# One stage in place of two for the nodes without links

## The diff under test

`settle` and `pass_on` become one stage, `lone_chain`. A step has four slots: attention of quad n, then layer 1 of quad n-1, layer 2 of n-2, layer 3 of n-3. x and h of these quads stay in SBUF; x is not stored any more, h is stored for `link_layers` only. GpSimd gathers, scatters and looks up in the same stage and takes its offsets from the tables in place. The loops are written out. The weights are folded layer by layer, the first before the loop, the others at the end of the first two steps. `attend` clears four tiles with ScalarE, and the sort sends the program to its general path if node 0 is not among the linked quads' places.

```diff
+            then(V.tensor_scalar(tail[0:1, :], place[0:1, 0:1], pl.linked[0] * pl.QR - 0.5, None, ALU.is_gt))
...
-                if quad.q >= 4:
+                if quad.q < 4:
+                    pool.wait_ge(xo_clear, quad.q + 1)
+                else:
                     pool.wait_ge(x1_ready, quad.q - 3)
...
+            for j in range(4):
+                nothing = con["ident"][:, :].unsqueeze(1).to_broadcast([P, QT * D // P, P])
+                nc.scalar.activation(xo[j][:].rearrange("p t (a e) -> p (t a) e", e=P), nothing, ACT.Copy, scale=0.0).then_inc(xo_clear, 1)
...
-def settle(nc, pl, con, sgn, x, w, mask_embed, wl, wr, vectors, lw, x1_rows, h_rows):
...
+XR = 5
...
+class Chain:
+    def __init__(self, end):
+        self.end, self.steps, self.at, self.row = end, end + LAYERS, {}, []
+        layers = 0
+        for n in range(self.steps):
+            for k in range(LAYERS + 1):
+                if 0 <= n - k < end:
+                    s = Slot(n, k, len(self.row), layers)
+                    self.at[n, k] = s
+                    self.row.append(s)
+                    layers += k > 0
+    def turns(self, n):
+        for k in range(LAYERS + 1):
+            yield k, self.at.get((n, k)), self.at.get((n, k + 1) if k < LAYERS else (n + 1, 0))
...
+def lone_chain(nc, pl, con, sgn, x, w, mask_embed, wl, wr, vectors, lw, place_of, h_rows, out):
...
+        xs, x1 = ([sb(f"{n}{j}", [P, QT, D]) for j in range(XR)] for n in ("x", "x1_"))
+        h, hT = sb("h", [P, QT, D]), [sb(f"hT{j}", [P, 2, D]) for j in range(2)]
+        rows = [[sb(f"rows{k}_{j}", [P, QT, D]) for j in range(3)] for k in range(LAYERS)]
+        z = [sb(f"z{j}", [P, 2, D]) for j in range(2)]
+        hT_hi, hT_lo = ([[sb(f"{n}{u}{j}", [P, 2 * D], F32R) for j in range(2)] for u in range(2)] for n in ("hT_hi", "hT_lo"))
...
+            def gather(q):
+                if q >= XR:
+                    pool.wait_ge(done[0], 2 * (q - XR) + 2)
                 for t in range(QT):
+                    at = (Q0 + q) * QT + t
                     G.indirect_dma_start(
+                        out=xs[q % XR][:, t, :], out_offset=None, in_=x[:, :],
+                        in_offset=bass.IndirectOffsetOnAxis(ap=con["node"][:, at:at + 1], axis=0),
+                        bounds_check=n_bound, oob_is_err=False).then_inc(x_in[q % XR], 16)
+            def scatter(q):
+                pool.wait_ge(done[LAYERS], 2 * q + 2)
                 for t in range(QT):
+                    at = (Q0 + q) * QT + t
                     G.indirect_dma_start(
+                        out=out[:, :], out_offset=bass.IndirectOffsetOnAxis(ap=con["node"][:, at:at + 1], axis=0),
+                        in_=x1[q % XR][:, t, :], in_offset=None,
+                        bounds_check=n_bound, oob_is_err=False).then_inc(out_done[q % XR], 16)
...
+            for q in range(4):
+                gather(q)
+            G.memset(con["row_at"][:], pl.NP).then_inc(looks_clear, 1)
...
+            for n in range(NB + 4):
+                if n < LOOKS:
+                    look(n)
+                if n >= 4:
+                    scatter(n - 4)
+                if n + 4 < NB:
+                    gather(n + 4)
...
             def up(s, j):
                 if s.k == 0:
+                    pe.wait_ge(h_ready, s.q + 1)
+                elif s.k == 1:
+                    pe.wait_ge(h2_ready, s.q + 1)
                 else:
+                    pe.wait_ge(done[s.k - 1], 2 * s.q + 2)
+                past = chain.before(s, lambda o: True)
+                if past is not None and past.k:
+                    pe.wait_ge(lo_ready, 2 * past.m + j + 1)
+                elif past is not None:
+                    pe.wait_ge(hT_ready, 2 * past.q + j + 1)
+                mine = rows[s.k - 1][s.q3] if s.k else h
...
+            def bank_free(s, j):
+                past = chain.before(s, lambda o: o.u == s.u)
+                if past is not None:
+                    pe.wait_ge(done[past.k], 2 * past.q + j + 1)
...
             def dense(s, j):
+                if s.q == 0:
+                    pe.wait_ge(lw_ready, s.k)
+                pe.wait_ge(lo_ready, 2 * s.m + j + 1)
+                bank_free(s, j)
+                bank, own = ps_z[s.u][j], lw[s.k - 1]
+                nc.tensor.matmul(bank[:, :], con["ones_r"][:], own["b"][:].rearrange("r t d -> r (t d)"), start=True, stop=False)
                 for t in range(2):
                     region = bank[:, t * D:(t + 1) * D]
...
+            for j in range(2):
+                up(chain.row[0], j)
+            for n in range(chain.steps):
+                for k, s, ahead in chain.turns(n):
+                    for j in range(2):
+                        if ahead is not None:
+                            up(ahead, j)
+                        if s is not None and k:
+                            dense(s, j)
+                        elif s is not None:
+                            attended(s, j)
...
+            def normalize2(q, j):
+                if not 0 <= q < NB:
+                    return
+                if j == 0:
+                    act.wait_ge(norm2, q + 1)
+                    if q >= 3:
+                        act.wait_ge(stored[0][q % 3], 16 * (q // 3))
+                        act.wait_ge(done[1], 2 * q - 4)
+                for t in (2 * j, 2 * j + 1):
+                    ins = nc.scalar.activation(rows[0][q % 3][:, t, :], x1[q % XR][:, t, :], ACT.Relu,
+                                               bias=nmr2[:, q % 4, t:t + 1], scale=rstd2[:, q % 4, t:t + 1])
+                if j:
+                    ins.then_inc(h2_ready, 1)
+            def keep(s, j):
+                act.wait_ge(h_up, 2 * s.i + j + 1)
+                if s.k == 0:
+                    if s.q:
+                        act.wait_ge(z_up, 2 * chain.at[s.n - 1, 0].i + j + 1)
+                    nc.scalar.copy(hT[j][:].rearrange("p t d -> p (t d)"), ps_h[j][:, :]).then_inc(hT_ready, 1)
+                    return
+                past = chain.before(s, lambda o: o.k and o.u == s.u)
+                if past is not None:
+                    act.wait_ge(z_up, 2 * past.i + j + 1)
+                nc.scalar.copy(hT_hi[s.u][j][:], ps_h[j][:, :]).then_inc(hi_ready, 1)
...
+            for n in range(chain.steps):
+                for k, s, ahead in chain.turns(n):
+                    if ahead is not None:
+                        keep(ahead, 0)
+                    if k == 0:
+                        normalize(n + 1, 0)
+                    elif k == 3:
+                        normalize2(n, 1)
+                    if ahead is not None:
+                        keep(ahead, 1)
+                    if k == 1:
+                        normalize(n + 1, 1)
+                        deviation2(n)
+                    elif k == 2:
+                        normalize2(n, 0)
+                    elif k == 3:
+                        deviation(n + 2)
+                if n + 1 < LAYERS:
+                    take_root(n + 1)
+                    high_halves(n + 1)
...
             def keep_lo(s, j):
+                dve.wait_ge(hi_ready, 2 * s.m + j + 1)
+                V.tensor_tensor(hT_lo[s.u][j][:], ps_h[j][:, :], hT_hi[s.u][j][:].bitcast(F32),
                                 ALU.subtract).then_inc(lo_ready, 1)
             def close(s, j):
+                k, q, mine = s.k, s.q, slice(2 * j, 2 * j + 2)
+                bank = ps_z[s.u][j][:, :].rearrange("p (t d) -> p t d", t=2)
+                dve.wait_ge(z_up, 2 * s.i + j + 1)
+                if k == 0:
+                    if q >= XR:
+                        dve.wait_ge(out_done[s.q5], 64 * (q // XR))
+                    V.tensor_tensor(x1[s.q5][:, mine, :], xs[s.q5][:, mine, :], bank, ALU.add).then_inc(done[0], 1)
+                    return
+                own = rows[k - 1][s.q3][:, mine, :]
+                if k > 1:
+                    dve.wait_ge(done[k - 1], 2 * q + 2)
+                if k < LAYERS:
+                    if q >= 3:
+                        dve.wait_ge(stored[k][s.q3], 16 * (q // 3))
+                        dve.wait_ge(done[k + 1], 2 * q - 4)
+                    V.scalar_tensor_tensor(out=rows[k][s.q3][:, mine, :], in0=bank, scalar=0.0, in1=own,
+                                           op0=ALU.max, op1=ALU.add).then_inc(done[k], 1)
+                    return
+                if q:
+                    dve.wait_ge(done[k], 2 * q)
+                V.tensor_tensor(z[j][:], bank, own, ALU.add).then_inc(z_half, 1)
+                dve.wait_ge(z_half, 2 * q + j + 1)
+                V.tensor_tensor(x1[s.q5][:, mine, :], z[j][:], x1[s.q5][:, mine, :], ALU.add).then_inc(done[k], 1)
...
+            V.memset(b_rows[:], 0.0)
+            fold_weights(0)
+            statistics(0)
+            shift(0)
+            statistics(1)
+            low_halves(0)
+            last = None
+            for n in range(chain.steps):
+                for k, s, ahead in chain.turns(n):
```

(274 more changed lines are left out.)

397 lines of the change are left out of this document (54 added, 343 removed).

## What the kernel has to compute

```python
def block(x, src, dst):                       # x: 50000 x 256
    h = relu(layernorm(x))
    x = x + attention(h, src, dst) @ Wo.T + bo   # softmax over a node's incoming links
    h = relu(layernorm(x))
    h[0] = mask_embed
    y = h
    for i in range(3):
        agg = segment_sum(y[src], dst) / maximum(degree, 1)
        z = agg @ Wl[i] + b[i] + y @ Wr[i]
        z = (z - rmean[i]) * rsqrt(rvar[i] + 1e-5) * gamma[i] + beta[i]
        y = (relu(z) if i < 2 else z) + y
    return x + y
```

## Baseline

| | before |
|---|---|
| median of 3 runs | 4099.7 us (4096.67 to 4100.35) |
| the profiled execution | 4098.1 us |
| its span | 4096.5 us |
| PE busy | 3114.7 us (76%) |
| DVE busy | 2772.8 us (68%) |
| ACT busy | 1695.2 us (41%) |
| POOL busy | 2345.8 us (57%) |

### Profiler output for the unedited kernel

One profiled execution on the slowest core, in us unless ns is written; L12 is line 12 of the kernel. 1 busy time (PEld: TensorE's weight loads), 2 busy tenths in 40 slices (PEclk: granted clock), 3 DMA queues, 4 the chain that ended last, 5 costly groups with the idle time before them and its releaser, 6 DMA issues. The chain is left out here.

```text
span 4096.5 us, 64161 instructions
## 1 busy us (share of the span) xinstructions
PE 3114.7 (76%) x21327; PEld 2870.4 (70%) x21327; DVE 2772.8 (68%) x6213; ACT 1695.2 (41%) x3450; POOL 2345.8 (57%) x2497
## 2 busy tenths in 40 slices
PE   0004788999999937777599999978898799647773
PEld 0003677788888825555599999968898799647663
DVE  8954888888888856666577777755564566445552
ACT  0003455577777737767322222223443344212221
POOL 0146775355555235554277777757773774677773
PEclk9997899999999969999799999989998999878886
DMA  0010122122322235555465666536674765555552
GB/s 10 4 17 26 59 74 70 62 99 91 101 99 91 78 108 192 200 202 193 170 209 209 210 212 211 207 132 200 207 225 154 196 229 176 174 143 171 184 172 68
DMA packets 212330, 576.99 MB, mean 141 GB/s; under 512 B 68105, under 2 KB 73278, under 8 KB 212074
## 3 DMA queue, kind: packets, MB, share of 16 engines
q1 hardware_dynamic: 114922, 356.67, 24.5%
q0 software_dynamic: 97152, 217.09, 18.2%
HBM read 319.35 MB, written 258.67 MB: 141 GB/s over the span
## 5 line engine op out<-in xcount | busy, mean ns | idle before, releaser
L2059 POOL DMA_INDIRECT link_rows<-h_rows,row_at x672 | 718.2, 1069 | 323.6 <-issue 218.4
L2147 ACT ACTIVATE link_mean<-link_sm,inv_deg 128x256 f32<-128x256 f32 x480 | 204.9, 497 | 712.6 <-DVE link_sm L2185 712.6
L1887 ACT CAST pass_hT_hi<-pass_h 128x512 fp32r<-128x512 f32 x348 | 204.6, 588 | 529.4 <-PE pass_h L1848 529.4
L1904 DVE TENSOR_TENSOR pass_hT_lo<-pass_h,pass_hT_hi 128x512 fp32r<-128x512 f32 x348 | 240.2, 690 | 229.9 <-ACT pass_hT_hi L1887 229.7
L1866 PE MATMUL pass_z<-w_hi_s,pass_hT_lo 128*128 128x256 f32 x1392 | 392.7, 282 | 0.0
L1864 PE MATMUL pass_z<-w_hi_s,pass_hT_hi 128*128 128x256 f32 x1392 | 392.5, 282 | 0.0
L1865 PE MATMUL pass_z<-w_lo_s,pass_hT_hi 128*128 128x256 f32 x1392 | 392.5, 282 | 0.0
L2190 DVE TENSOR_TENSOR link_hT_lo<-link_h,link_hT_hi 128x512 fp32r<-128x512 f32 x240 | 165.4, 689 | 312.9 <-ACT link_hT_hi L2156 312.8
L2102 PE MATMUL link_a<-ident,link_mean 128*128 128x128 f32 x960 | 159.4, 293 | 244.5 <-ACT link_mean L2147 244.5
L853 POOL DMA_INDIRECT att_xo<-in_x,node x160 | 166.3, 1040 | 306.5 <-DVE att_x L1218 268.1
L1802 POOL DMA_INDIRECT pass_rid<-node_places,pass_sid x224 | 244.4, 1091 | 101.9 <-issue 55.8
(11 more groups left out here) (404 smaller groups left out, 10756.9 us busy)
## 6 DMA issues: line engine op xcount, KB each, us to landing
link_hs<-h_rows SPq DMA_DIRECT2D x120, 512.0 KB, 4.9
h_rows<-pass_rows SPq DMA_DIRECT2D x116, 512.0 KB, 4.0
h_rows<-link_res SPq DMA_DIRECT2D x80, 512.0 KB, 3.4
x_rows<-lone_x SPq DMA_DIRECT2D x58, 512.0 KB, 2.9
h_rows<-lone_ho SPq DMA_DIRECT2D x58, 512.0 KB, 4.2
pass_rows<-h_rows SPq DMA_DIRECT2D x58, 512.0 KB, 4.4
pass_xs<-x_rows SPq DMA_DIRECT2D x58, 512.0 KB
x_rows<-att_x SPq DMA_DIRECT2D x40, 512.0 KB, 2.9
```

Of the source, the lines that this page charges most:

```text
L1904: V.tensor_tensor(hT_lo[s.i2][j][:], ps_h[j][:, :], hT_hi[s.i2][j][:].bitcast(F32), ALU.subtract).then_inc(lo_ready, 1)
L2059: G.indirect_dma_start(out=rows[s % RS][:, t, :], out_offset=None, in_=h_rows[q.k][:, :], in_offset=bass.IndirectOffsetOnAxis(ap=con["row_ ...
```

## Expected

TensorE was taken to bound the merged stage: 58 steps of 18.5 us, 1073 us, plus 70 us for the ends, 1143 us against about 1277. Predicted 3962 us, 8 times in 10 between 3900 and 4045 us.

## Measured

Faster: a run takes 4.7% less time than it did.

The changed kernel takes 3905.56 us (median of 4 runs, 3899.88 to 3906.75) against 4098.18 us for the kernel before in the same comparison: ratio 0.9529, 95% interval 0.9513 to 0.9546. The profiled spans are 3898.2 and 4096.5 us, 198.3 us apart.

The account below looks back on a forecast made before the run.

Parts of the forecast that it names:

- waits between engines, not an engine, set the pace of `settle`: In `settle`: no engine full, 7.8 us a quad, with TensorE busy 5.6 us of each, VectorE 5.3, ScalarE 5.5.
- TensorE sets the step of the merged stage: Merged stage: TensorE 17.5 to 18.1 us a step, above GpSimd 15.7, VectorE 14.3 plus gaps and ScalarE 9 us.
- the stores and loads of x and h were not the limit: Transfers of x and h that the merged stage drops: claimed not to be the limit; no separate saving given.
- The mis-sized term: Merged stage's step: taken as 18.5 us, with small losses at slots where VectorE also does statistics; 58 steps, 1073 us.
- TensorE's own work: TensorE in a merged step: 12.5 us plus at most 5.6, likely 5, giving 17.5 to 18.1 us.
- The prediction's own sum: Both stages, about 1277 us, become 1143 us (1073 for 58 steps plus 70): some 135 us less.
- TensorE's own estimate: TensorE's 17.5 to 18.1 us a merged step; the lower edge adds 5 us for attention to 12.5.
- a fuller queue: Merged stage: 16 of attention's 26 matmuls, products with `w["vo"]`, run in a fuller queue, so likely 5 us, not 5.6.
- The 70 us for start and end: Merged stage's ends: 70 us added, from 62 us to the first quad in `settle` and three emptier steps at the end.
- The strongest way to be slower: Merged stage: in-order engines with few buffers block each other, clock 0.91, 22 us a step, about 4170 us; chance of slower 0.07.

## Review

### Why the prediction was right, and which term was off

The main cause: one stage fills TensorE where two stages in a row left it waiting. In `settle` a ring between VectorE and ScalarE (each waiting 2.0 us a quad for the other) set 7.71 us a quad, with TensorE waiting 2.7 us of it in most quads, and TensorE stood still for 35.4 us between the stages. In the merged stage TensorE is busy for all 800 us of the steady window, and the attention of a quad adds 4.8 us to a step and no more. By these rows 58 x (7.71 - 4.8) = 169 us and the gap of 35 us are 204 us; the next stage starts 197.2 us earlier, the rest being differences at the stages' ends and quads of `settle` a little off 7.71 us.

- **That waits between engines, not an engine, set the pace of `settle`: right, and shown.** With the second normalization's shift one quad later, and both stages kept, the kernel took 3989.7 us: 108.1 us of the 196.7 us between 4097.8 us and the 3901.1 us of the merged stage with its traffic put back. The quad fell from 7.71 to 5.79 us.
- **That TensorE sets the step of the merged stage: right.** It is busy 800 of 800 us at clock 1.00. With 16 of 128 matmuls a step left out the kernel took 3800.0 us, 105.5 us less, so the other engines were not what set 17.36 us.
- **That the stores and loads of x and h were not the limit: right.** With all of them put back in the merged stage the kernel took 3901.1 us against 3905.6 us, the intervals overlapping, though the DMA share rose from 0.44 to 0.71.
- **The mis-sized term: 18.5 us a step; it was 17.36.** The prediction put TensorE's own work at 17.5 to 18.1 us and went to 18.5 for slots in which VectorE also does statistics. TensorE never waited there: it is busy 800 of 800 us, and without the products a step took 15.5 us, so the other engines had 1.9 us to spare. 58 x 1.14 = 66 us of saving were thus left out. The prediction's own sum, 4099.7 - 134, comes to 3966 us, of which it made 3962; measured were 3905.6 us, and 3899.9 us in the execution that was profiled.
- **The lower edge of TensorE's own estimate was nearly exact.** 12.5 + 5 = 17.5 us from the rows of the two stages; 17.36 was measured. The reason given for 5 in place of 5.6 us a quad, a fuller queue, was not the main one: 5.6 is the mean of quads with 5.0 us of work and of quads with some 6.6 us, whose first products ran at the lower clock (0.51 in a window over eight of them). In the steady window of the merged stage the clock is 1.00 and no product is slow.
- **The 70 us for start and end: right in sum, by luck in its parts.** From the first gather at 1473.3 us to the end of the last scatter at 2551.5 us are 1078.2 us; less 58 x 17.36 = 1006.9 us, 71.3 us remain. The prediction took 62 us for the start, from `settle`, where VectorE folds the weights of all three layers before the first quad, and left 8 us for the three emptier steps at the end. In the merged stage the first quad's attention is added at 1502.0 us, 29 us after the first gather; the first three steps, into which the folding of the other two layers falls, take about 11 us more than steady ones; and the emptier steps at the end add 31 us.
- **The strongest way to be slower did not come.** It had the engines hold each other up and the granted clock fall to 0.91 as in `settle`. In the steady window of the merged stage the clock is 1.00, with TensorE busy throughout. In `settle` itself the lower clock was not what cost the time: quads with slow first products took 7.7 us like the others, as TensorE's wait fell from 2.7 to 1.0 us. With the ring opened the clock there was 1.00, and every 8 products in the window took 1.89 us.

Writing out the loops is a part of the change too, and a small one: alone it brought 8.5 us (4089.3 us), all in `settle`. The 88.6 us between the kernel with the ring opened (3989.7 us) and the merged stage with its traffic put back (3901.1 us) were not taken apart by runs. By the traces they are about 58 x (5.79 - 4.8) = 57 us, about 33 us of gap between the stages, and the ends. Nor was it tested alone that GpSimd no longer copies its offsets before each transfer; in `settle` GpSimd was busy 107 of 200 us.

### What to carry to other kernels

Where one stage is full on an engine and its neighbour waits in a ring of hand-overs, it can pay to put the two in one step: here the added cost was the work of the full engine, 4.8 us in place of 7.7 us a quad, because every other engine got through a step in less. Count them all for that, the issue time of indirect transfers on GpSimd too (twelve at 1.31 us are 15.7 us of a 17.36 us step). A sum of busy time is only the least that an engine needs: without the products a step took 15.5 us, with VectorE busy 176 of 200 us, because the engines waited for each other. And before merging, look for the ring itself: six changed lines that moved the second normalization's shift and its use one quad later gave more than half of this gain.

### What had not been expected of the hardware

A matmul of full fp32 data (`lone_p` from `w["vo"]`; fp32r is the type that the code gives the two halves into which the layers' operands are split) has two records in the trace, 928 for 464 in the code, and 4 of them with 256 columns took 1.72 us (1796.64 to 1798.36 us), 0.43 us each; an fp32r matmul of that size followed its neighbour after 0.12 us in the kernel after:

```profile
2534.72 0.28 PE L1535 MATMUL lone_z<-w_hi_s,lone_hT_hi 128*128 128x256 f32 x1
2534.84 0.28 PE L1536 MATMUL lone_z<-w_lo_s,lone_hT_hi 128*128 128x256 f32 x1
```

The ratio is 3.6. The Trainium skill, "FP8 and Floating Point Precision", section "TensorE Precision Notes", says that true FP32 takes four passes through the array. A ratio of 3.6 lies near that, but no run here shows how many passes an fp32r matmul takes. The products are 3.4 of the 4.8 us that the attention slot costs.

Raising the DMA share of a stage from 0.44 to 0.71 (152 to 243 GB/s) changed no engine's pace in the records: 5898 and 5899 matmuls, 649.27 and 648.82 us of VectorE in 800 us.
